# Perceiver layer: order and PSUM banks of the query products, and the engine that casts the first three tiles

**Trace summary.** How to read it: one execution, slowest core, us unless ns; L and a number is a source line. 1 busy time by engine, 2 the same in 40 slices (tenths; PEclk the granted TensorE clock), 3 DMA queues, 4 the chain that set the end, 5 groups by cost and what they waited for, 6 DMA issues and landing times.

```text
span 237.3 us, 5226 instructions
## 1 busy us (share of the span) xinstructions
PE 213.6 (90%) x2143; PEld 161.9 (68%) x2143; DVE 133.6 (56%) x255; ACT 141.6 (60%) x238; POOL 90.1 (38%) x69
## 2 busy tenths in 40 slices
PE   0899877999999999989999999995958999999993
PEld 0785344777878777867788698853846777777751
DVE  2256675656747565536776027475288866666201
ACT  2165899778988979655664676478424942256200
POOL 2005489899999999976200000020000000000000
PEclk9999999999999999999999999998876999999999
DMA  6999769979999899985993209000292069990001
GB/s 196 350 414 425 252 130 223 158 152 161 186 162 194 156 200 167 126 183 96 293 386 99 83 14 343 3 1 0 34 390 111 3 194 345 334 354 20 3 0 44
DMA packets 68208, 41.44 MB, mean 175 GB/s; under 512 B 54604, under 2 KB 64532, under 8 KB 67860
## 3 DMA queue, kind: packets, MB, share of 16 engines
q1 hardware_dynamic: 68184, 41.10, 66.4%
HBM read 27.21 MB, written 0.26 MB: 116 GB/s over the span
## 4 chain that ended last, share of the span: by engine, by line
PE 81%; DVE 10%; ACT 5%; issue 2%; DMA 1%; POOL 0%; DVEq 0%; ACTq 0%
PE ps L518 18%; PE ps L482 15%; PE ps L642 12%; PE ps L624 5%; PE ps L422 5%; PE ps L568 4%; PE ps L583 4%; PE ps L649 3%; PE ps L547 3%; PE ps L446 3%; DVE region_q L906 2%; DVE nmax L1042 2%; PE ps L536 2%; PE ps L503 2%; PE ps L576 2%
## 5 line engine op out<-in xcount | busy, mean ns | idle before, releaser
L1042 DVE TENSOR_REDUCE nmax<-ps 128x1 f32<-128x1024 f32 x32 | 39.1, 1222 | 32.6 <-PE ps L482 32.6
L482 PE MATMUL ps<-region_x,region_q 128*128 128x512 f16 x192 | 46.7, 379 | 2.3 <-DVE region_q L906 1.5
L518 PE MATMUL ps<-region_t,region_c 128*128 128x128 f16 x768 | 47.6, 219 | 0.0
L518 PEld LDWEIGHTS ps<-region_t,region_c 128*128 128x128 f16 x768 | 45.2, 98 | 3.1
L787 ACT ACTIVATE region_p<-ps,nbias 128x1024 f32<-128x1024 f32 x32 | 35.9, 1121 | 17.1 <-DVE nbias L1044 17.1
L377 POOL TENSOR_TENSOR region<-region_p,region 128x1024 f16<-128x1024 f32 x19 | 40.3, 2131 | 8.0 <-ACT region L772 7.7
L482 PEld LDWEIGHTS ps<-region_x,region_q 128*128 128x128 f16 x192 | 17.4, 98 | 19.7 <-issue 2.8
L908 DVE TENSOR_TENSOR region_t<-ps,region_t 128x512 f16<-128x512 f32 x34 | 22.1, 687 | 11.5 <-ACT region_t L824 7.1
L772 ACT CAST region<-region_p 128x1024 f16<-128x1024 f32 x19 | 19.9, 1047 | 0.6
L736 ACT CAST region_t<-ps 128x512 f16<-128x512 f32 x26 | 13.9, 588 | 7.4 <-PE ps L422 7.4
L342 POOL TENSOR_TENSOR rstd<-vare,mhalf 128x1 f32<-128x1 f32 (+1 forms) x5 | 3.8, 768 | 36.6 <-DVE vare L920 36.6
(11 more groups left out here) (144 smaller groups left out, 342.3 us busy)
## 6 DMA issues: line engine op xcount, KB each, us to landing
region_k<-in_L_ffn_w_dram SPq DMA_DIRECT2D x4, 1024.0 KB, 8.4
region<-in_L_ffn_w_dram SPq DMA_DIRECT2D x4, 1024.0 KB, 10.3
region_c<-in_L_ffn_w_dram SPq DMA_DIRECT2D x4, 1024.0 KB, 7.5
region_q<-in_L_ffn_w_dram SPq DMA_DIRECT2D x4, 1024.0 KB, 7.5
ctx_in<-in_ctx_dram SPq DMA_DIRECT2D x4, 512.0 KB, 6.1
region_k<-in_L_attn_v_dram SPq DMA_DIRECT2D x1, 2048.0 KB, 15.2
region<-in_L_attn_k_dram SPq DMA_DIRECT2D x1, 2048.0 KB, 17.6
region_a<-in_L_xattn_Wq_dram SPq DMA_DIRECT2D x2, 512.0 KB, 5.5
```

Of the source, the lines that this page charges most:

```text
L482: mm = pe.matmul(score_ps(g)[:, half * BANK:(half + 1) * BANK], qt[:, qw, b, 2 * t:2 * t + 2, :], ctxT[:, b % 2, cw, half * BANK:(half + 1 ...
L518: mm = pe.matmul(bank(1, PV)[:, q * P:(q + 1) * P], ctx_sb[:, b, cw, c], pT[:, g % TURNED, pw, c, :], start=(c == 0 and cw + pw == 0), sto ...
L1042: dve.tensor_reduce(nmax[:, g:g + 1], score_ps(g), AX.X, ALU.max, negate=True).then_inc(nmax_ok, 1)
```

**Old kernel.**

| what | value |
|---|---|
| time, median of 3 runs | 238.1 us (237.38 to 239.19) |
| profiled execution | 239.06 us, span 237.3 us |
| TensorE busy | 213.6 us, 90% of the span |
| VectorE, ScalarE, GpSimd busy | 133.6, 141.6, 90.1 us |
| chain that ended last | TensorE 81%, VectorE 10%, ScalarE 5% |
| first scores start, tile 8's scores start | 19.13 us, 42.91 us |
| exponent of tile 4 starts | 34.05 us |
| transpose of context 1 | 4.5 us from issue to landing |
| a cast by ScalarE, 128x1024 (L772) | 1047 ns |

**Task.**

```
qh = layernorm(x) @ Wq                  # heads of 64
kh = ctx @ Wk ; vh = ctx @ Wv
scores = qh . kh * 64**-0.5
attn = softmax(scores)                  # over 1024 keys
x = x + (attn . vh) @ Wo + bo
x = x + gelu(s / norm(s) * sqrt(2048)) @ v     # s = layernorm(x) @ k^T
x = x + routed experts(layernorm(x))
```

**Patch.** It does four things. The query products are made in the order of the tiles: query pair 0, its key products, pair 2's query product, then scores(0), with the later pairs made between the scores of tiles 1 to 4. They go through other PSUM banks. The first scores wait for the low part of their own tile alone (`g + 1`), where they waited for four. And GpSimd casts the high part of the first three staged tiles (0, 1, 2) itself, ahead of its subtraction, in ScalarE's place. The transposed key weights have two semaphores in place of one, the router weights and the cast of context 0 (`context_hi(0)`) move to other places in their engines' programs, and the sync engine drops a wait on the high part.

```diff
--- before.py
+++ after.py
@@ -165,7 +165,7 @@
         turned = sem("turned")
         turn_act = sem("turn_act")
         turn_dve = sem("turn_dve")
-        wkT_ps, wkT_ok = sem("wkT_ps"), sem("wkT_ok")
+        wkT_ps, wkT_act, wkT_dve = sem("wkT_ps"), sem("wkT_act"), sem("wkT_dve")
         xT_ps, xT_ok = sem("xT_ps"), sem("xT_ok")
         small_ps, small_ok = sem("small_ps"), sem("small_ok")
         ctx_hi = sem("ctx_hi")
@@ -236,6 +236,7 @@
         STEPS = TILES + 2
         ctx_at = {3: 1, 9: 2, 18: 3}
         k_at = {12: 0, 15: 1, 21: 2, 24: 3}
+        POOL_HI = 3
         staged_items = []
         for g in range(TILES):
             staged_items += [("p", g)] if g in dma_tiles else []
@@ -252,6 +253,7 @@
         def first_unit(g):
             return SETUP + 2 * pe_tiles.index(g)
         EH = E // 2
+        qk_banks = [bank(0, 2), bank(0, 3)] + 2 * [bank(1, TURN0), bank(1, TURN1)] + [bank(1, PV), bank(1, MISC)]
         MISC_ORDER = [("r", 0), ("r", 1), ("r", 2), ("r", 3), ("r", 4), ("v", 0), ("v", 1), ("r", 5), ("r", 6), ("r", 7)]
         misc_no = {key: n for n, key in enumerate(MISC_ORDER)}
         block = stack.enter_context(nc.Block())
@@ -303,7 +305,6 @@
                 sp.dma_start_transpose(ctxT[:, b % 2].rearrange("p w (c t) -> p (w c) t", t=P),
                                        ctx_sb[:, b].rearrange("p w c d -> p (w c d)")).then_inc(ctx_turned[b], 16)
             def turn_staged(key, dst):
-                sp.wait_ge(part_hi, item_no[key] + 1)
                 sp.wait_ge(part_lo, item_no[key] + 1)
                 sp.dma_start_transpose(dst, staged[:, slot(key)].rearrange("p w k -> p (w k)")).then_inc(part_turned[slot(key)], 16)
             for g in range(TILES):
@@ -373,7 +374,12 @@
                         link(pool.tensor_copy(slot_no[64 * n:64 * n + 64, j, at_:at_ + CAP], count17[64 * n:64 * n + 64, :]))
                 pool.sem_inc(consts, 1)
             def staged_lo(key, src):
-                pool.wait_ge(part_hi, item_no[key] + 1)
+                n = item_no[key]
+                if n < POOL_HI:
+                    pool.wait_ge(exped, key[1] + 1)
+                    link(pool.tensor_copy(staged[:, slot(key), 0], src))
+                else:
+                    pool.wait_ge(part_hi, n - POOL_HI + 1)
                 pool.tensor_tensor(staged[:, slot(key), 1], src, staged[:, slot(key), 0], ALU.subtract).then_inc(part_lo, 1)
             def value_op(n):
                 piece, op = divmod(n, 3)
@@ -435,11 +441,6 @@
                     mm = pe.transpose(bank(0, 2)[:, (c * NJ + j) * P:(c * NJ + j + 1) * P], xn[:, j, c * P:(c + 1) * P],
                                       ident[:, :])
             mm.then_inc(xT_ps, 1)
-            pe.wait_ge(wk_in, 16)
-            for m in range(MC):
-                mm = pe.transpose(bank(1, 2 + m // 4)[:, (m % 4) * P:(m % 4 + 1) * P], wk_sb[:, m * P:(m + 1) * P], ident[:, :])
-                if m % 4 == 3:
-                    mm.then_inc(wkT_ps, 1)
             def queries(m, dst):
                 for mm_ in (m, m + 1):
                     for c in range(DC):
@@ -454,18 +455,21 @@
                                        start=True, stop=True)
                         if mm_ % 2:
                             mm.then_inc(qk_ps, 1)
+            def turn_wk(half):
+                for m in range(4 * half, 4 * half + 4):
+                    mm = pe.transpose(bank(1, 2 + half)[:, (m % 4) * P:(m % 4 + 1) * P], wk_sb[:, m * P:(m + 1) * P], ident[:, :])
+                mm.then_inc(wkT_ps, 1)
+            pe.wait_ge(wk_in, 16)
+            turn_wk(0)
             pe.wait_ge(wq_in[0], 16)
             pe.wait_ge(xT_ok, 1)
             queries(0, bank(0, 0))
-            queries(2, bank(0, 1))
+            turn_wk(1)
             turn_ctx(0)
-            pe.wait_ge(wkT_ok, 2)
+            pe.wait_ge(wkT_act, 1)
             pe.wait_ge(q_act, 1)
             query_keys(0, (bank(0, 2), bank(0, 3)))
-            pe.wait_ge(q_dve, 1)
-            query_keys(2, (bank(0, 0), bank(0, 1)))
-            pe.wait_ge(wq_in[1], 16)
-            queries(4, bank(1, PV))
+            queries(2, bank(1, 2))
             def scores(g):
                 b, t = divmod(g, TPB)
                 if t == 0:
@@ -474,7 +478,7 @@
                     else:
                         pe.wait_ge(turn_dve, 2)
                 if g < TPB:
-                    pe.wait_ge(qk_lo, max(g + 1, 4 if g < 2 else 0))
+                    pe.wait_ge(qk_lo, g + 1)
                 if g >= 2:
                     pe.wait_ge(exped, g - 1)
                 for qw, cw in PARTS:
@@ -652,25 +656,31 @@
             for g in range(STEPS):
                 if g < TILES:
                     scores(g)
-                if g == 2:
-                    pe.wait_ge(q_dve, 2)
-                    query_keys(6, (bank(1, PV), bank(1, MISC)))
-                    pe.wait_ge(qk_lo, 6)
-                if g >= 2 and g - 2 not in dma_tiles:
-                    turn_probs(g - 2)
                 if g == 0:
-                    queries(6, bank(1, MISC))
-                if g == 1:
-                    pe.wait_ge(q_act, 2)
-                    query_keys(4, (bank(1, TURN0), bank(1, TURN1)))
-                if g == 3:
-                    pe.wait_ge(qk_lo, 8)
+                    pe.wait_ge(wkT_dve, 1)
                     pe.wait_ge(rw_ok, 1)
                     pe.wait_ge(b1_in, 16)
                     for c in range(DC):
                         pe.transpose(bank(1, MISC)[:, c * E:(c + 1) * E], rw_sb[:, c * P:(c + 1) * P], ident[0:E, 0:E])
                     pe.transpose(bank(1, MISC)[:, 64:64 + E * HC], b1_sb[:, :],
                                  ident[0:E * HC, 0:E * HC]).then_inc(small_ps, 1)
+                if g == 1:
+                    pe.wait_ge(q_act, 2)
+                    query_keys(2, (bank(1, TURN0), bank(1, TURN1)))
+                    pe.wait_ge(wq_in[1], 16)
+                    pe.wait_ge(small_ok, 1)
+                    queries(4, bank(1, MISC))
+                if g == 3:
+                    pe.wait_ge(q_dve, 1)
+                    query_keys(4, (bank(1, TURN0), bank(1, TURN1)))
+                    queries(6, bank(1, PV))
+                if g == 4:
+                    pe.wait_ge(q_dve, 2)
+                    query_keys(6, (bank(1, PV), bank(1, MISC)))
+                if g >= 2 and g - 2 not in dma_tiles:
+                    turn_probs(g - 2)
+                if g == LAG:
+                    pe.wait_ge(qk_lo, 8)
                 if g >= LAG:
                     if (g - LAG) % GT == 0:
                         spread_recip((g - LAG) // GT)
@@ -737,7 +747,6 @@
             def context_hi(b):
                 act.wait_ge(ctx_ld[b], 16)
                 act.copy(ctx_sb[:, b, 0], ctx_in32[:, b % 2]).then_inc(ctx_hi, 1)
-            qk_banks = [bank(0, 2), bank(0, 3), bank(0, 0), bank(0, 1)] + [bank(1, n) for n in (TURN0, TURN1, PV, MISC)]
             def qk_hi_part(n):
                 act.wait_ge(qk_ps, n + 1)
                 act.mul(qt[:, 0, :, 2 * n:2 * n + 2, :], qk_banks[n].rearrange("p (b q s) -> p b q s", b=B, q=2),
@@ -745,16 +754,15 @@
             act.wait_ge(xT_ps, 1)
             act.copy(xT[:, :, :], bank(0, 2)).then_inc(xT_ok, 1)
             act.wait_ge(wkT_ps, 1)
-            act.copy(wkT[:, 0:4, :], bank(1, 2)).then_inc(wkT_ok, 1)
+            act.copy(wkT[:, 0:4, :], bank(1, 2)).then_inc(wkT_act, 1)
             act.wait_ge(q_ps, 1)
             act.copy(qhT[:, 0:2, :], bank(0, 0)).then_inc(q_act, 1)
             for half in range(2):
                 copy_turned(half, ctxT[:, 0, 0, half * BANK:(half + 1) * BANK])
-            for n in range(4):
-                qk_hi_part(n)
-            act.wait_ge(q_ps, 3)
-            act.copy(qhT[:, 4:6, :], bank(1, PV)).then_inc(q_act, 1)
-            context_hi(0)
+            qk_hi_part(0)
+            qk_hi_part(1)
+            act.wait_ge(q_ps, 2)
+            act.copy(qhT[:, 2:4, :], bank(1, 2)).then_inc(q_act, 1)
             def misc_copy(key, dst):
                 act.wait_ge(misc_ps, misc_no[key] + 1)
                 act.copy(dst, bank(1, MISC)).then_inc(misc_act, 1)
@@ -786,10 +794,15 @@
                             act.wait_ge(turned, first_unit(g - 3) + 2)
                     act.activation(probs[:, g % 3, :], score_ps(g), ACT.Exp, bias=nbias[:, g:g + 1],
                                    accum_out=den[:, g:g + 1]).then_inc(exped, 1)
+                if g == 0:
+                    qk_hi_part(2)
+                    qk_hi_part(3)
                 if g == 1:
-                    for n in range(4, 8):
-                        qk_hi_part(n)
-                if g in dma_tiles:
+                    context_hi(0)
+                if g in (2, 3):
+                    qk_hi_part(2 * g)
+                    qk_hi_part(2 * g + 1)
+                if g in dma_tiles and g >= POOL_HI:
                     act.wait_ge(exped, g + 1)
                     staged_hi(("p", g), probs[:, g % 3])
```

(30 more changed lines are left out.)

**Effect.** New time over old: 1.0068, so slower.

The changed kernel takes 239.58 us (median of 20 runs, 238.27 to 240.46) against 237.87 us before (median of 20, 236.72 to 239.19): ratio 1.0068, 95% interval 1.0052 to 1.0085. It is slower, by 1.7 us, where no change was forecast.

What follows compares the result with a forecast made beforehand. TensorE was taken to bound the kernel, busy throughout from 38.3 us, a stretch opened by rden. A gain of 0 to 0.4 us against a 0.4 us wait for context 1's transpose summed to about nothing: 238.0 us, range 236.0 to 240.2.

Steps and rivals of the forecast that it cites:

- The path: GpSimd starts near 23.5 us, tile 1 ends near 33.5, context_lo(1) near 38.7, transpose of context 1 comes at about 43.3.
- The strongest way to slower: GpSimd falls further behind; exponents 4 to 8 and context 1's transpose hold TensorE 3 us: 241 us; over 1% slower 0.15.
- the sum "about nothing": Up to tile 8's scores on TensorE: rden's gain of 0 to 0.4 us against a wait of 0.4 us.
- a wait of 0.4 us: Ahead of tile 8's scores: context 1's transpose comes at about 43.3 us, where those scores started at 42.9.
- a gain of 0 to 0.4 us: At the opening of TensorE's full stretch: rden falls at 37.8 to 38.2 us, where it was at 38.14.
- about 3 us forward: First scores on TensorE: two query products and one pair of query-key products no longer stand ahead of them.
- the likeliest of the three cases: Whole kernel's time: within 1% of before, chance 0.65; faster by over 1% had 0.20, slower by over 1% 0.15.

**Why the prediction was wrong.**

**The main cause.** GpSimd's added casts, on top of a later start, make the transpose of context 1 (the second batch's context, against which its scores are taken) late: it is issued at 38.27 us where it was issued at 36.35, and TensorE stands idle for 1.05 us in front of tile 8's scores, the first of that batch, in a stretch that was full before. With the casts given back to ScalarE and the rest of the change kept, the kernel took 237.34 us, ratio 0.9964 to the kernel before (0.993 to 0.9999); with them it took 239.58 us, ratio 1.0068. With the casts kept and GpSimd's start brought forward, by casting context 0 in a gap of ScalarE, it took 237.16 us. In both the wait is gone. With only the transpose made late in the kernel before, by one reordering on GpSimd, it took 239.01 us, 0.62% over. Taking the casts off GpSimd is thus worth 2.2 us: the late transpose makes a loss out of what is without it a gain just clear of noise. It is shown as the cause of the sign; the size of the loss has other parts, named below, whose cause stays open.

**What held.** The path was right in nearly every time of the first trace. GpSimd was to start at 23.5 us and started at 23.10; the low part of tile 1, its second tile, was to end near 33.5 us and ended at 32.97; context 1's low part near 38.7 us, and it ended at 38.24; the transpose was to come at 43.3 us and came at 42.93. The strongest way to slower, GpSimd falling behind and holding TensorE through exponents 4 to 8 and that transpose, happened in part, at 239.6 us and not 241: from 38.3 to 60 us TensorE's only idle time is the wait for the transpose.

**Step that failed: the sum "about nothing", from a wait of 0.4 us.** The prediction set a gain of 0 to 0.4 us, by which rden (the first reciprocal of the softmax sums, which opens TensorE's full stretch) was to come earlier, against a wait of 0.4 us, the landing (43.3 us) less the old start of tile 8's scores (42.9). The two are not to be added: a fixed landing time swallows any gain in front of it, and the later of the two counts. By the prediction's own figures that makes a loss of 0.4 us. The terms were off too. In the first trace of each kernel rden came at 37.06 us, where 37.8 to 38.2 was foreseen, since tile 1's low part and with it exponent 4 came 0.6 us earlier than reckoned (33.06 us for 33.7). So the gain was about 1.0 us and the wait 1.05 us, and tile 8's scores started 0.07 us late (42.98 us for 42.91). In the second trace of each, nearer to the medians, they started 1.45 us late (43.81 us for 42.36). The transfer took the same in both (4.66 and 4.68 us); what differs is the next step.

**Step that was missing: the pace of the first products.** The sum took the work ahead of the first scores as moved and not as changed in pace. The first scores were to come about 3 us forward; they came 3.6 us forward between the first traces (19.13 to 15.54 us) and 2.2 us between the second (18.58 to 16.34). The table aligns all traces by two times: the start of the context's turning on TensorE, and the time from there to attend of tile 2, the first multiplication with the values behind tile 8's scores. In the kernel before, a second query product, 1.99 us by later rows, stands ahead of the turning; in the last two columns it is taken off the start and added to the rest.

| kernel | turning starts | attend of tile 2 | start, aligned | rest, aligned |
|---|---|---|---|---|
| before, two traces | 13.74, 13.20 | 45.07, 44.52 | 11.75, 11.21 | 33.32, 33.31 |
| after, two traces | 11.68, 12.48 | 45.32, 46.15 | 11.68, 12.48 | 33.64, 33.67 |
| before, transpose alone made late | 13.52 | 45.39 | 11.53 | 33.86 |
| after, ScalarE casts | 11.55 | 43.74 | 11.55 | 32.19 |
| after, context 0 cast earlier | 12.97 | 44.03 | 12.97 | 31.06 |
| after, key weights turned first | 11.43 | 45.09 | 11.43 | 33.66 |

Where a kernel has two traces, the rest repeats within 0.03 us. In it the new order without GpSimd's casts is worth 33.31 - 32.19 = 1.1 us, the casts cost 33.65 - 32.19 = 1.5 us, and the change as made loses 0.3 us. The start column adds 1.27 us between the second traces, from 8 matmuls that took 3.55 us where later ones take 1.99, and nothing between the first.

Whether that is the new order's doing stays open. In the changed order TensorE has a gap of 0.28 us ahead of the first query product, where half of the key weights were turned before. With that half put back in the gap, and the transpose left late, the product took 2.33 us and the time was 239.14 us, ratio 1.0046 (1.0017 to 1.0075) against 1.0068 (1.0052 to 1.0085): the intervals overlap, and one trace is too few, as products of 2.66 and 2.79 us were also seen with the gap in place. In the table the three traces of the old order start between 11.21 and 11.75 us, the four with the gap between 11.55 and 12.97. The granted clock reads 1.00 in this stretch in all traces, so the records do not show the slow pace as a lower level. The Trainium skill, on its page "TensorE: Matmul & The Clock Gate", in Part 1 on the clock gate, says that how many matmuls run slowly at a kernel's start varies from run to run. The traces agree with the variation (2.79 and 3.55 us for one kernel), and do not show its cause.

**What no trace shows: the clock.** In 5 of its 20 executions the changed kernel had a mean granted clock of 0.971 to 0.975, and their median is 240.23 us; the other 15, at 0.981 to 0.985, have 239.23 us. Of the kernel before's executions in the two later measurements none of 20 was below 0.981 in the one, with a median of 237.9 us, and 2 of 23 were in the other, at 240.6 and 240.7 us; its first trace is of such an execution too (0.977). So at a like clock about 1.3 us of the 1.7 us stay, and the rest may be the clock. None of the changed kernel's executions at the lower clock was traced, so where it falls, and whether the change brings it on, stays open.

**A range that held for a centre that didn't.** 239.58 us lies inside 236.0 to 240.2, and the move is within 1%, the likeliest of the three cases; but 238.0 was given as no change, and the change is a clear loss.

**What to carry to other kernels.**

When a change brings the limiting engine earlier to a point, look for every transfer that must have landed by then and work out its slack afterwards, not against the old start: here 2 us of slack on one transpose (landing at 40.9 us, wanted at 42.9, in the first trace of the kernel before) were used up from both sides. Before work is moved to an engine that is seldom waited for, ask what it issues next; three casts of 1.04 us in GpSimd's queue also delayed a context that had nothing to do with those tiles. And compare traces only of executions near their medians: of the two kernels here, the first traces put the faster one's span (237.3 us) above the slower one's (236.4).

**What the runs showed of the hardware that was not expected.**

Behind the attention the granted clock falls to half for stretches, and how much of the work they cover differs between executions of one kernel. In the windows from 175 to 182 us, of the first and the second trace of the kernel before, the clock column (third from the right) is 0.51 and 0.76:

```profile
175.00:182.00 7.00, 5.94 (x92) 4.88 (x93) 5.75 (x20) 2.60 (x6) 0.55 (x1) 0.51 0.69 256
```

```profile
175.00:182.00 7.00, 5.87 (x109) 4.87 (x108) 5.92 (x20) 2.75 (x7) 0.55 (x1) 0.76 0.59 217
```

The level is half of full speed, 1.2 against 2.4 GHz, for nearly all of the 7 us in the first and for half of them in the second; ahead of that, from 168 to 175 us, TensorE was busy for 5.12 and 4.87 of 7 us. From the start of the products with the bank's values to the end of the span the first took 237.3 - 147.83 = 89.5 us and the second 235.9 - 147.27 = 88.6 us; that is 0.9 us of the 1.4 us by which the first span is longer, and 0.55 us lie ahead of attend of tile 2. Both are the same program, so this difference is not the change's.
